# One ring of seven PSUM banks, unit loads from SBUF, and a re-ordered list of pieces in a transformer layer

**Profiler page.** One profiled execution on the slowest core, in us unless ns is written; L12 is line 12 of the kernel. 1 busy time (PEld: TensorE's weight loads), 2 busy tenths in 40 slices (PEclk: granted clock), 3 DMA queues, 4 the chain that ended last, 5 costly groups with the idle time before them and its releaser, 6 DMA issues.

```text
span 347.5 us, 4341 instructions
## 1 busy us (share of the span) xinstructions
PE 274.1 (79%) x1486; PEld 158.1 (45%) x1486; DVE 186.9 (54%) x322; ACT 177.9 (51%) x272; POOL 90.3 (26%) x132
## 2 busy tenths in 40 slices
PE   0326497367899789996989999699899888889596
PEld 0215376133244233552546636235473445449486
DVE  1589660956477778784751477756317840015301
ACT  2325465115457767563764465456727678742230
POOL 5784602515005012222400041142002326002000
PEclk9999769658699999996999999969999999999789
DMA  4830018656020712301100222030001000000101
GB/s 101 220 86 0 0 60 214 219 162 239 20 75 18 257 45 67 82 15 45 48 0 4 89 69 72 3 93 0 3 2 45 2 4 0 0 0 2 45 2 45
DMA packets 14325, 21.30 MB, mean 61 GB/s; under 512 B 5072, under 2 KB 8144, under 8 KB 14304
## 3 DMA queue, kind: packets, MB, share of 16 engines
q1 hardware_dynamic: 13344, 19.06, 18.5%
q0 software_dynamic: 768, 1.57, 1.8%
q10 hardware_dynamic: 192, 0.39, 0.6%
HBM read 12.89 MB, written 7.86 MB: 60 GB/s over the span
## 4 chain that ended last, share of the span: by engine, by line
PE 59%; ACT 12%; DVE 12%; POOL 5%; issue 5%; DMA 3%; SPq 2%; ACTq 1%; POOLq 0%; DVEq 0%
PE ps L998 11%; PE ps L1021 11%; PE ps L1070 10%; PE ps L1079 9%; ACT prob L591 5%; PE ps L986 5%; DVE negmax L810 5%; PE ps L967 5%; PE ps L1050 3%; PE ps L975 3%; DVE z L704 3%; DMA prob<-in_L_ffn_in_weight_dram 2%; PE ps L1059 1%; ACT prob L594 1%; ACT L591 1%
## 5 line engine op out<-in xcount | busy, mean ns | idle before, releaser
L810 DVE TENSOR_REDUCE negmax<-ps 128x2 f32<-128x1024 f32 x74 | 89.4, 1221 | 42.0 <-PE ps L986 41.7
L591 ACT ACTIVATE prob<-ps 128x1024 f32<-128x1024 f32 x61 | 62.5, 1025 | 48.6 <-PE ps L998 48.6
L998 PE MATMUL ps<-QS,KS 50*128 50x512 f32 x192 | 59.5, 513 | 15.0 <-ACT prob L591 13.3
L998 PEld LDWEIGHTS ps<-QS,KS 50*128 50x128 f32 x192 | 23.9, 192 | 71.7 <-ACT prob L591 27.3
L986 PE MATMUL ps<-KS,QS 48*128 48x512 f32 x192 | 48.9, 464 | 9.1 <-DVE negmax L810 8.4
L1021 PE MATMUL ps<-prob,VU 128*32 128x512 f32 x384 | 54.2, 637 | 0.2 <-ACT prob L591 0.2
L594 ACT ACTIVATE prob<-ps 128x512 f32<-128x512 f32 x70 | 38.5, 595 | 13.9 <-PE ps L998 13.6
L1079 PE MATMUL ps<-w,hid 128*128 128x192 f32 x192 | 32.9, 328 | 0.0
L813 DVE TENSOR_REDUCE negmax<-ps 128x1 f32<-128x512 f32 x44 | 28.4, 685 | 7.5 <-PE ps L986 7.5
L986 PEld LDWEIGHTS ps<-KS,QS 48*128 48x128 f32 x192 | 23.0, 205 | 19.8 <-DVE negmax L810 12.4
L1079 PEld LDWEIGHTS ps<-w,hid 128*128 128x128 f32 x192 | 31.1, 190 | 1.1 <-issue 1.0
(11 more groups left out here) (137 smaller groups left out, 417.4 us busy)
## 6 DMA issues: line engine op xcount, KB each, us to landing
qk_parts<-parts SPq DMA_DIRECT2D x12, 512.0 KB, 3.8
QS<-qk_parts SPq DMA_DIRECT2D x72, 64.0 KB, 2.3
KS<-qk_parts SPq DMA_DIRECT2D x66, 64.0 KB, 2.3
out_dram<-h SPq DMA_DIRECT2D x4, 384.0 KB, 2.3
prob<-in_L_ffn_in_weight_dram SPq DMA_DIRECT2D x1, 576.0 KB
w<-in_L_ffn_out_weight_dram SPq DMA_DIRECT2D x1, 576.0 KB, 4.8
KS<-qk_parts ACTq DMA_DIRECT2D x6, 64.0 KB, 3.7
QS<-mrows SPq DMA_DIRECT2D x24, 8.0 KB
```

The lines of the kernel that those rows point to most:

```text
L591: act.activation(prob[:, at:at + 2, :], ps[:, bank:bank + 2, :], ACT.Exp, scale=SCALE).then_inc(by_act, 2)
L810: dve.tensor_reduce(negmax[:, e:e + 2], ps[:, bank:bank + 2, :], AX.X, ALU.max, negate=True).then_inc(by_dve, 2)
L998: mm(ps[:, act_bank(), :], KS[u % RING][rows, j // 2, kt * P:(kt + 1) * P], QS[u % RING][rows, j // 2, :], start=True, stop=True).then_inc ...
```

**Old kernel.**

| | before |
|---|---|
| time, median of 3 runs | 351.75 us (350.29 to 356.53) |
| profiled execution: time / span | 349.33 / 347.5 us |
| granted TensorE clock, mean share of full | 0.921 |
| PE busy | 274.1 us (79%) |
| DVE busy | 186.9 us (54%) |
| ACT busy | 177.9 us (51%) |
| POOL busy | 90.3 us (26%) |
| chain that ended last | PE 59%, ACT 12%, DVE 12%, POOL 5%, issue 5%, DMA 3% |

**Computes.**

```python
h = weight[x]                                         # x: 4 x 512 token numbers
n = layernorm(h)
s = round_pow2(abs(n).max(axis=(0, 1)) ** 0.35 / abs(qkv_weight).max(axis=0) ** 0.65)
qkv = (n / s) @ (qkv_weight * s).T + qkv_bias         # 12 heads of 16
p = softmax(q @ k.T * 16 ** -0.5)
h = h + (p @ v) @ proj_weight.T + proj_bias
h = h + gelu(layernorm(h) @ in_weight.T + in_bias) @ out_weight
```

**Modification.** All PSUM banks but the one of the products with V form one ring of seven, given out in the order of `pieces()`; each use waits for the last reader of that bank, ScalarE or VectorE. A pair of scores whose first index divides by four is exponentiated in two single instructions, the other pair in one if its banks are neighbours. `qk_parts` is gone: units are loaded from `parts` in SBUF, each load at once when its part is there, and the first unit's as its high and low parts appear. In the preparation ScalarE normalises batches 1 to 3, VectorE takes the last batch's magnitudes from PSUM, GpSimd computes the powers ahead of its fills, and the FFN's first weights are turned in steps 1 to 4 of the attention. The third batch's Q and K are made in steps 5, 8 and 11 and the fourth's in 15, 18 and 22. The third batch's first FFN matmuls stand behind the last step, between the turns and projections of the fourth. Half of the loads of the Q and K weights are issued by ScalarE's queue.

```diff
-        A_BANK, A_RING, D_BANK, D_RING, O_BANK = 0, 3, 3, 4, 7
+        BANKS, O_BANK = 7, 7
...
-            def dve_bank():
-                nonlocal d
-                if d >= D_RING:
-                    pe.wait_ge(by_dve, d - D_RING + 1)
...
+            def take(i, *key):
+                for reader, count in let_go[key][i]:
+                    pe.wait_ge(reader, count)
+                return banks[key][i]
...
+                first, second = banks["scores", e]
+                if second == first + 1 and e % HPU:
+                    act.wait_ge(for_act, place["scores", e])
+                    act.activation(prob[:, at:at + 2, :], ps[:, first:first + 2, :], ACT.Exp, scale=SCALE).then_inc(by_act, 2)
                 else:
...
-                engine.dma_start(to[at:at + HD, :, :].rearrange("r h s -> r (h s)").bitcast(F32),
-                                 qk_parts[b, g, part, rows, :].rearrange("(d h) s -> d h s", d=HD)[
-                                     :, 2 * slot:2 * slot + 2, :].rearrange("d h s -> d (h s)")).then_inc(qk_in[u % RING], 16)
+                engine.dma_start(to[at:at + HD, :, :].bitcast(F32),
+                                 parts[row:row + UNIT_CH // 2, g, part, :].bitcast(F32)).then_inc(qk_in[u % RING], 16)
...
+            def normal(b):
+                act.wait_ge(shifted, b)
+                for t in range(b * TT, (b + 1) * TT):
+                    act.activation(z[:, b % 2, t % TT, 0:C], h[:, t, :], ACT.Identity, scale=rstd[:, t:t + 1],
+                                   bias=shift[:, t:t + 1]).then_inc(z_done, 1)
...
-        LEAD = 34
+        LEAD = 40
...
+        for n in range(4):
+            visit(1 + n, "w1", n)
+        for b, steps in ((2, (5, 8, 11)), (3, (15, 18, 22))):
+            for tile, n in enumerate(steps):
+                visit(n, "qk", b, tile)
...
-            for i in range(QKT):
-                yield "qk", 0, i
-            for i in range(2):
-                yield "v", 0, i
-            yield "load", 0
-            for i in range(QKT):
-                yield "qk", 1, i
-            for i in range(2):
-                yield "v", 1, i
...
+            yield "qk", 0, 0
+            yield "load", 0
+            for i in range(1, QKT):
+                yield "qk", 0, i
+            yield "v", 0, 0
+            yield from maxima(4)
+            yield "v", 0, 1
+            yield from maxima(8)
+            yield "v", 1, 0
+            yield from maxima(12)
+            yield "v", 1, 1
             yield from maxima(ELEMS)
+            yield "split", 0
+            yield "qk", 1, 0
+            yield "smooth", 2
+            yield from maxima(ELEMS + 2)
+            yield "qk", 1, 1
             yield "turn_max", 0
-            for i in range(QKT):
-                yield "qk", 2, i
-                yield from maxima(ELEMS + 2 * i + 2)
+            yield from maxima(ELEMS + 6)
+            yield "qk", 1, 2
             yield from maxima(EARLY)
...
+            for m in range(2):
+                yield "f1", LAST - 1, m
             yield "turn_out", UNITS - 1
-            yield "f2", LAST - 1, 0
+            for m in range(2, 4):
+                yield "f1", LAST - 1, m
             yield "turn_attn", LAST, 1
-            yield "f2", LAST - 1, 1
+            for m in range(4, FT):
+                yield "f1", LAST - 1, m
             for i in range(2):
                 yield "project", LAST, i
-            for t in range(2, TT):
+            for t in range(TT - 1):
                 yield "f2", LAST - 1, t
             for c in range(2):
                 yield "turn_z", LAST, c
+            yield "f2", LAST - 1, TT - 1
             for m in range(FT):
                 yield "f1", LAST, m
```

More of the change, by code:

```diff
@@ L106, in decoder_layer @@
         X = [[sb(f"X{i}_{n}", [P, SEQ], F32R) for n in ("hi", "lo", "both")] for i in range(2)]
-        Z = [sb(f"Z_{n}", [P, SEQ], F32R) for n in ("hi", "lo", "both")]
+        Z_all = [sb(f"Z_{n}", [P, SEQ], F32R) for n in ("hi", "lo", "both")]
         xT = sb("xT", [P, 2, BATCH * SEQ])
@@ L172, in decoder_layer @@
         weight_jobs += [([(piece(wp_nat, CH, j, c), c * C + j * CH) for c in range(2) for j in range(2)], projT, None, 0)]
[L173 to L174 removed]
         def job_views(n):
             _, dst, c, col = weight_jobs[n]
[L179 removed]
+            bank = ps[:, 4 + n, 0:JOB_COLS]
             if c is None:
@@ L197, in decoder_layer, with visit @@
         EARLY = 26
-        LEAD = 34
+        LEAD = 40
+        Z = [Z_all if b < LAST else X[(LAST - 1) % 2] for b in range(BATCH)]
         VISITS = {}
[L202 to L213, removed]
+        def visit(n, *piece_of):
+            VISITS.setdefault(n, []).append(piece_of)
@@ L214, in decoder_layer @@
+        for u in range(1, UNITS):
+            visit(max(4 * u - 5, 0), "split", u)
+        visit(1, "turn_max", 1)
+        visit(1, "smooth", 3)
+        for n in range(4):
[3 more added lines that the diff above has]
+                visit(n, "qk", b, tile)
+        visit(13, "v", 2, 0)
+        visit(14, "v", 2, 1)
+        visit(25, "v", 3, 0)
+        visit(26, "v", 3, 1)
         for u in range(UNITS):
@@ L265, in pieces @@
                 yield "scores", e
             for n in range(STEPS):
-                goal = min(EARLY + 6 * n, 4 * n + LEAD - 2)
+                goal = min(EARLY + 6 * n, 4 * n + LEAD - 4)
                 for half in range(2):
[L269 to L273, removed]
-                    yield from maxima(goal)
-                    if half == 0:
-                        yield "weigh", n
@@ L277, in pieces @@
[L277 to L281, removed]
+                    if n + 1 < STEPS:
+                        yield "scores", 4 * n + 4 + 2 * half
+                    goal = min(EARLY + 6 * n + 3 * half + 3, 4 * n + LEAD - 2 + 2 * half)
+                    yield from maxima(goal)
+                yield "weigh", n
@@ L295, in pieces @@
                 yield "f2", LAST, t
[L298 to L311, removed]
+        FOR_ACT = ("scores", "qk", "v", "turn_max", "turn_attn", "turn_z", "f1", "w1")
@@ new lines, in decoder_layer @@
+        FOR_DVE = ("max", "turn_out", "project", "f2")
+        place, banks, let_go, full_place, low_place = {}, {}, {}, {}, {}
+        taken = act_banks = dve_banks = 0
+        holder = [()] * BANKS
+        for key in pieces():
+            kind = key[0]
+            if kind not in FOR_ACT and kind not in FOR_DVE:
+                continue
+            count = 2 if kind in ("scores", "max") else 1
+            banks[key] = [(taken + i) % BANKS for i in range(count)]
+            let_go[key] = [holder[bank] for bank in banks[key]]
+            taken += count
+            if kind in FOR_ACT:
+                act_banks += count
+                place[key] = act_banks
+            else:
+                dve_banks += count
+                place[key] = dve_banks
+            reader = by_act if kind in FOR_ACT else by_dve
+            for i, bank in enumerate(banks[key]):
+                holder[bank] = ((reader, place[key] - count + i + 1),)
+            if kind == "max":
+                for i in range(count):
+                    place["maximum", key[1] + i] = dve_banks - count + i + 1
+            if kind == "qk" and key[1] == 0:
+                holder[banks[key][0]] += ((lo_done, key[2] + 1),)
+            if kind in ("turn_attn", "turn_z") and key[1] == LAST:
+                low_place[key] = len(low_place) + 1
+                holder[banks[key][0]] += ((last_low, low_place[key]),)
+            if kind == "w1" or kind == "qk" and key[1] > 0 or kind in ("turn_attn", "turn_z") and key[1] < LAST:
+                full_place[key] = len(full_place)
@@ L333, in _ @@
                 for half, (side, g) in enumerate(halves):
-                    row = side * C + g * UNIT_CH
-                    sp.dma_start(wq_nat[half * UNIT_CH:(half + 1) * UNIT_CH, tile, 0:C],
-                                 qkv_w[row:row + UNIT_CH, :].rearrange("(h d) c -> d h c", d=HD)).then_inc(wq_in, 16)
+                    for slot in range(2):
+                        at, row = half * UNIT_CH + slot * UNIT_CH // 2, side * C + g * UNIT_CH + slot * UNIT_CH // 2
+                        if side == 0:
+                            sp.dma_start(wq_nat[at:at + UNIT_CH // 2, tile, 0:C],
+                                         qkv_w[row:row + UNIT_CH // 2, :].rearrange("(h d) c -> d h c", d=HD)).then_inc(wq_in, 16)
             sp.dma_start(wv_nat[:, :, 0:C], qkv_w[2 * C:3 * C, :].rearrange("(j p) c -> p j c", p=CH)).then_inc(wv_in, 16)
@@ L341, in _ @@
                 for half, (side, g) in enumerate(halves):
[L342 to L345, removed]
+                    for slot in range(2):
+                        at, row = half * UNIT_CH + slot * UNIT_CH // 2, side * C + g * UNIT_CH + slot * UNIT_CH // 2
+                        sp.dma_start(qkb[at:at + UNIT_CH // 2, tile:tile + 1],
```

(143 more changed lines are left out.)

196 lines of the change are left out of this document (90 added, 106 removed).

**Effect.** Change in run time: -4.5%.

| | before | changed |
|---|---|---|
| time, median | 351.75 us (3 runs, 350.29 to 354.85) | 336.29 us (4 runs, 334.59 to 338.12) |
| ratio | | 0.955, 95% interval 0.945 to 0.965 |
| the same comparison again, beside the first experiments | 348.41 us (8 runs, 346.50 to 351.38) | 336.49 us (4 runs, 335.44 to 337.05); 0.964, 0.958 to 0.971 |
| profiled execution: time / span | 349.33 / 347.5 us | 338.12 / 336.3 us |

Some executions show a lower granted clock and take over 1.5% longer than the fastest of their kernel, and the medians and ratios from here on leave them out (1 of 4 and 5 of 13 of the kernel before in this table). The change is faster by 12 to 15.5 us; 21 us less, 331 us, was forecast, between 318 and 344.

What follows compares the result with a forecast made beforehand. The prediction took TensorE to bound the kernel from the first exponential on, behind 84 us of serial preparation. It summed 351.75 - 19 + 9 - 7 - 4 = 331 us, between 318 and 344 us 8 times in 10.

Steps and rivals of the forecast that it cites:

- The attention starts 19 us earlier: Serial preparation ahead of the first exponential: 6 us and 13 us less, so the attention starts near 65 us.
- 6 us less up to the first Q and K product: Preparation: powers first, last magnitudes read from PSUM by VectorE and normalising on ScalarE save 6 us.
- 13 us from the product to the first maximum: Preparation: with loads from SBUF, maxima start some 8 us behind the product, not 20.6: 13 us less.
- The 20 us from the first maximum to the first exponential, kept: End of the preparation: this 20 us stretch was assumed to stay unchanged.
- About 9 us of work move into the steps: Attention steps: batch 2's Q and K products and first FFN weight turns add about 9 us of TensorE.
- 7 us back from the ring: Attention steps: TensorE waits 24 us for two rings' readers; seven banks mean waiting for older exponentials, 7 us back.
- 4 us less in the tail: Tail: 7.25 us of FFN matmuls leave the steps and half fill waits for last turns and normalisation, 4 us less.
- The way to end slower: Steps: late VectorE holds up scores, no wait saved; if maxima are held up too, about 358 us; slower: chance 0.04.

Runs made afterwards that it cites:

- the first experiments: First four experiments, on one chip: changed kernel unaltered (336.49 us), with two rings (360.71), with third batch's first FFN back in the steps (345.99), with VectorE normalising batches 1 to 3 (336.47).

**Why the time fell by less than forecast, and elsewhere.**

**The cause of the gain.** The common ring of seven banks is the main cause of the 12 to 15.5 us gained, and the place of the third batch's first FFN matmuls the second. Put alone into the kernel before, the ring took it from 348.6 to 340.1 us (8.5 us; the interval leaves 3.6 to 10.3). With the banks split again into three and four, the changed kernel took 360.7 instead of 336.5 us, which is 24.2 us more and slower than the kernel before. With three banks for ScalarE a pair of scores needs a bank of the pair just in front of it; TensorE waited 13 us for exponentials in the steps, in the kernel before as in the changed one with two rings. With seven in common, the pair takes banks given out seven places earlier, and TensorE waited 3.2 us for banks with exponentials. The FFN's 30 matmuls are worth 9.5 us where they stand now (346.0 us with them back in the steps). These sizes cannot be added up to the total: the parts depend on each other. Why the rest of the change with two rings is 12 us slower than the kernel before was not taken apart; its steps have less idle time (22.1 against 25.0 us) but 13.9 us more busy time, at a granted clock of 0.90 instead of 0.95. What the loads from SBUF, the larger lead of the maxima and the single exponentials are worth by themselves no run shows.

**"The attention starts 19 us earlier" failed.** It started 3.4 us earlier, 81.0 instead of 84.4 (82.1 in a second profile of the changed kernel). With the ring alone it started at 82.6, so it is not shown that the new preparation moved the first exponential at all. The forecast had three parts:

- *6 us less up to the first Q and K product, with the power of the magnitudes ahead of GpSimd's fills, the last magnitudes read from PSUM and ScalarE normalising.* The forecast went by GpSimd's weight splits and fills, which stand in the chain of waits in front of the power at 41.1 us. But the power also needs the largest magnitude, and that was ready only 1.0 us before, as two rows of the kernel before show:

```profile
39.93 0.16 DVE L766 TENSOR_REDUCE xmax<-xmax_b 128x2 f32<-128x8 f32 x1
```

```profile
41.09 0.68 POOL L457 TENSOR_TENSOR xpow<-xmax,powers 128x2 f32<-128x2 f32 x1
```

  So taking GpSimd's work out of the way alone could give 1.0 us; for more, the magnitudes themselves had to come sooner, and they came later (xmax at 42.8 instead of 39.9 us). The first Q and K product moved from 43.8 to 46.7 us, 2.9 us the wrong way. Twelve bias loads in place of six held the load queue 3.8 us longer, the 576 KB load behind them fell on the gathers, rows came 2.3 us late, and VectorE's small operations fell under GpSimd's splits. With that one load issued last, the product began at 42.6 us and the kernel took 332.4 us. Which engine normalises mattered little: on VectorE the kernel took 336.5 us, as on ScalarE. The Trainium skill, "SBUF — State Buffer", section "SBUF: two separate sides", says that GpSimd and VectorE (in its operations with two SBUF inputs, among others) share a port pair as an exclusive lock: whichever starts first has it for the whole instruction, and the other is blocked. The trace agrees that VectorE is blocked, but not for how long: its two-input operation on four columns took 3.1 us and ended with the last of three splits of 1.0 us each, not with the first.
- *13 us from the product to the first maximum.* It was 8.7: that stretch fell from 20.6 to 11.9 us and not to 8. It was 3.6 us until SyncE's queue sent its first load, eight of the unit's twelve loads left that queue one after the other in 5.3 us, and the first maximum's matmul began at 57.9 us, when the last had landed.
- *The 20 us from the first maximum to the first exponential, kept.* They became 22.4, for more of TensorE's work stands there now, the products that make V and the next batch's Q and K: it was busy for 19.6 us of the stretch instead of 13.7. Much of it ran at half clock, but that is not new. First before, then changed, in the columns of the stretches (the clock is third from the end):

```profile
60.00:70.00 10.00, 3.33 (x10) 1.15 (x8) 9.87 (x9) 1.75 (x3) 5.14 (x4) 0.64 0.66 217
70.00:80.00 10.00, 7.30 (x19) 3.99 (x19) 4.80 (x5) 0.95 (x2) 2.31 (x4) 0.51 0.51 147
```

```profile
60.00:64.00 4.00, 4.00 (x18) 3.18 (x18) 3.10 (x4) 0.49 (x1) 0.00 (x0) 0.50 0.35 82
64.00:68.00 4.00, 4.00 (x17) 3.02 (x16) 2.61 (x3) 0.49 (x1) 0.00 (x0) 0.50 0.41 99
68.00:72.00 4.00, 4.00 (x12) 2.28 (x11) 2.36 (x2) 0.79 (x2) 0.43 (x2) 0.50 0.42 101
```

  What a full clock would give there was not tried. An earlier first product is not passed on in full either: with the 576 KB load last it came 4.3 us earlier than in the changed kernel, and the first exponential 2.6 us.

**"About 9 us of work move into the steps" was about right.** Three Q and K tiles at 1.4 us and four weight turns at 0.6 to 0.9 us make some 7 us.

**"7 us back from the ring" was right for the ring alone:** on the kernel before it took 8.5 us off the time and 7.5 us off TensorE's idle time in the steps (25.0 to 17.5). The mechanism, older exponentials to wait for, was the forecast's. Its reading was not: the 24 us that it took for waits in the steps are sums over the whole kernel, and all but 1.2 of the 9.1 us for maxima lay ahead of the first exponential. In the steps TensorE waited 15.5 us for the two readers, 14.3 of them for exponentials. In the new order the ring is worth more, 24.2 us.

**"4 us less in the tail" had the mechanism and not the size.** The prediction counted the waits that the 30 FFN matmuls fill. It left out the clock: without them TensorE idles behind the last step and works on at 0.50, so that 20 projection matmuls took 4.6 instead of 2.2 us. With them back in the steps, the steps are 9.0 us longer and the tail not shorter at all.

So the total came near in part by luck, by two errors against each other. What the forecast comes to for each stretch, and what the two profiles of the changed kernel show against the one of the kernel before, in us:

| | up to the first exponential | steps | tail |
|---|---|---|---|
| forecast | -19 | -5 | +3 |
| measured | -3.4 and -2.3 | -9.0 and -12.8 | +1.2 and +1.2 |

The forecast put some 16 us too much on the start, where most of the change was said to act, and 4 to 8 us too little on the steps.

**The way to end slower, a common ring that ties TensorE to the slower reader, did not come true:** in the changed kernel's steps TensorE waited 3.2 us for banks with exponentials and 1.0 us for banks with maxima.

**What to carry to other kernels.**

Where TensorE feeds two readers in one fixed order, give the PSUM banks out of one ring in that order, each use waiting for the last reader of its bank: split by reader, the tighter ring was the limit here. Work without a deadline can be worth most in the gaps of a serial tail, where here it also went with the full clock. Before counting a queue's work as saved, look at when the other inputs of the instruction behind it were ready; and recount small loads, as each takes its turn ahead of what stands behind it.

**What was not expected of the hardware.**

- Small loads were dear by their number: the six bias loads took 3.75 us of the issuing queue and twelve half as large took 7.55 us, about 0.63 us each; the one load of 576 KB took 0.54 us of it.
- In the changed kernel TensorE was granted half its clock over 12 us of dense matmuls (4.00 us busy in each four, from 60 to 72 us), after a wait of 3.9 us for loads.
- In the kernel with the 576 KB load last, ScalarE's normalisation of four 128x192 tiles took 1.86 us, though GpSimd's splits began before its last tile, and 1.85 to 1.86 us without them. In the changed kernel VectorE's operations on four columns took 1.9 to 3.1 us beside GpSimd's work and 0.14 to 0.18 us without.
